# ScalarE's order in the first quarter of a chunk: direct half read first, copy of rotated x behind the third rounding

**Trace summary.** One profiled execution on the slowest core, in us unless ns is written; L12 is line 12 of the kernel. 1 busy time (PEld: TensorE's weight loads), 2 busy tenths in 40 slices (PEclk: granted clock), 3 DMA queues, 4 the chain that ended last, 5 costly groups with the idle time before them and its releaser, 6 DMA issues.

```text
span 1751.6 us, 19606 instructions
## 1 busy us (share of the span) xinstructions
PE 1678.9 (96%) x7304; PEld 867.2 (50%) x7304; DVE 1595.1 (91%) x465; ACT 1069.2 (61%) x1129; POOL 1518.7 (87%) x646
## 2 busy tenths in 40 slices
PE   4799999999999999999999999999999999999997
PEld 2445545545545545545544545545554555455442
DVE  6799999999999999999989999999999999999985
ACT  4566666666666666666666566666566665666641
POOL 5698988989988989988988988988988988889983
PEclk9899999999999999999999999999999999999998
DMA  9555576655576656676655666655766556766532
GB/s 246 139 123 142 144 178 145 149 140 146 145 179 145 148 143 146 145 177 145 148 133 138 161 163 153 145 131 138 176 145 156 144 133 148 173 147 147 123 84 52
DMA packets 77824, 256.71 MB, mean 147 GB/s; under 512 B 14496, under 2 KB 15648, under 8 KB 77600
## 3 DMA queue, kind: packets, MB, share of 16 engines
q1 hardware_dynamic: 76864, 252.24, 59.8%
q10 hardware_dynamic: 864, 3.21, 0.7%
HBM read 137.43 MB, written 0.52 MB: 79 GB/s over the span
## 4 chain that ended last, share of the span: by engine, by line
DVE 32%; issue 19%; ACT 15%; POOL 10%; PE 10%; DMA 10%; SPq 3%; ACTq 0%; DVEq 0%; POOLq 0%
DVE pairs L304 17%; DVE pairs L313 13%; DMA x_fine<-xT 9%; POOL low L248 6%; ACT high L465 5%; PE z L386 5%; PE z L373 5%; POOL pairs L259 4%; ACT coarse_ps L444 3%; ACT relus L483 2%; ACT h_base L476 2%; SPq L200 2%; ACT coarse_ps L458 2%; DVE sums L323 1%; SPq L174 1%
## 5 line engine op out<-in xcount | busy, mean ns | idle before, releaser
L248 POOL TENSOR_TENSOR low<-pairs,high 128x1024 fp32r<-128x1024 f32 x507 | 1204.6, 2396 | 199.8 <-ACT high L465 196.2
L313 DVE TENSOR_TENSOR pairs<-x_fine,coarse_ps 128x3072 f32<-128x3072 f32 (+1 forms) x256 | 988.2, 3863 | 91.3 <-PE z L386 48.9
L386 PE MATMUL z<-pairs,w 128*64 128x512 f32 x4096 | 909.3, 597 | 4.9 <-DVE pairs L313 4.1
L465 ACT ACTIVATE high<-pairs 128x1024 fp32r<-128x1024 f32 x512 | 527.2, 1048 | 361.0 <-DVE pairs L304 353.6
L304 DVE TENSOR_TENSOR pairs<-x_fine,coarse_ps 128x4096 f32<-128x4096 f32 x127 | 560.7, 4415 | 10.8 <-DMA x_fine<-xT 5.8
L386 PEld LDWEIGHTS z<-pairs,w 128*64 128x64 f32 x4096 | 283.5, 137 | 565.7 <-issue 556.7
L373 PE MATMUL z<-high,w_hi 128*128 128x512 f32 x1024 | 418.8, 409 | 19.4 <-POOL low L248 17.2
L373 PE MATMUL z<-high,w_lo 128*128 128x512 f32 x1024 | 404.1, 395 | 0.0
L373 PE MATMUL z<-low,w_hi 128*128 128x512 f32 x1024 | 402.2, 393 | 0.0
L259 POOL TENSOR_TENSOR pairs<-x_fine,h_coarse 128x1024 f32<-128x1024 f32 x132 | 317.9, 2409 | 17.2 <-ACT coarse_ps L458 12.9
L458 ACT ACTIVATE coarse_ps<-h_coarse 128x1024 f32<-128x1024 f32 x224 | 227.9, 1018 | 95.3 <-DVE pairs L313 70.5
(11 more groups left out here) (19 smaller groups left out, 78.7 us busy)
## 6 DMA issues: line engine op xcount, KB each, us to landing
h_coarse<-h_base SPq DMA_DIRECT2D x448, 256.0 KB, 3.6
x_coarse<-xT SPq DMA_DIRECT2D x256, 256.0 KB, 4.9
x_fine<-xT SPq DMA_DIRECT2D x128, 256.0 KB, 4.6
x_fine<-xT SPq DMA_DIRECT2D x64, 512.0 KB, 7.2
pairs<-w1t ACTq DMA_DIRECT2D x4, 512.0 KB, 11.9
w<-w2t ACTq DMA_DIRECT2D x1, 1024.0 KB, 21.7
y<-y_sb SPq DMA_DIRECT2D x8, 64.0 KB
small_sb<-small ACTq DMA_DIRECT2D x1, 65.0 KB, 5.8
```

The costliest lines, as they stand in the source:

```text
L248: nc.gpsimd.tensor_tensor(low1[:, q % PAIRS1, a], pairs1[:, q % PAIRS1, a], high1[:, t % HIGHS].bitcast(fp32), ALU.subtract).then_inc(lo_m ...
L313: nc.vector.tensor_tensor(pairs2[:, g % PAIRS2, 0:n], x_fine[:, c % FINE, 0:n], spread(s, n), ALU.mult).then_inc(pairs_made, 1)
L386: mm = nc.tensor.matmul(z2[F * h:F * h + F, :], w2[:, NA * b + a, :], pairs2[:, g % PAIRS2, a, h * HALF:(h + 1) * HALF], start=(b == 0 and ...
L465: nc.scalar.activation(high1[:, t % HIGHS], pairs1[:, q % PAIRS1, a], ACT.Copy).then_inc(hi_made, 1)
```

**Starting point.**

| what | value |
|---|---|
| median of three runs | 1750.89 us |
| profiled execution, its own time / span | 1753.43 us / 1751.6 us |
| busy: TensorE, VectorE, GpSimd, ScalarE | 1678.9, 1595.1, 1518.7, 1069.2 us |
| shares of the chain that ended last | VectorE 32%, issue 19%, ScalarE 15%, GpSimd 10%, TensorE 10%, DMA 10% |
| of it, `relus` at line 483 / `h_base` at line 476 | 2% / 2% |
| line 483, first and last start | 63.2 us, 1699.4 us (31 chunks apart) |
| start of the hidden half's read in five chunks running | 848.01, 902.10, 956.25, 1008.79, 1061.37 us |
| one quarter on TensorE, no stall in it | layer 1 from 892.94 us, layer 2 ends at 905.69 us |
| layer 1 matmuls after the stall at 908 us | 0.63 us each to 911.94 us, then 0.39 us |
| VectorE's two layer-2 products ahead of the sum | 899.00 us, 7.68 us long |

**Computes.**

```python
def _cin_layer(x0, hidden, W, b, n_fields, h_prev):
    Wr = W.reshape(W.shape[0], n_fields, h_prev)
    z = jnp.einsum('ofh,bef,beh->boe', Wr, x0, hidden) + b[:, None]
    return jax.nn.relu(z)
x0 = jnp.transpose(x, (0, 2, 1))
z1 = _cin_layer(x0, x0, W1, b1, F, F)              # 128 outputs
direct1, nxt = (z1[:, :H1, :], z1[:, H1:, :])      # 64 direct, 64 hidden
hidden1 = jnp.transpose(nxt, (0, 2, 1))
z2 = _cin_layer(x0, hidden1, W2, b2, F, H1)        # 64 outputs
return jnp.sum(jnp.concatenate([direct1, z2], axis=1), axis=-1)
```

**Patch.** In a quarter that begins a chunk, ScalarE reads the direct half ahead of the hidden half, rounds the third tile, and then makes the copy for the next quarter's layer 1. Before, it was: hidden half, copy, third rounding, direct half. The other quarters keep their order. TensorE waits for both reads.

```diff
@@ tensor: squares1(c)
                 if c > 0:
-                    pe.wait_ge(z1_read, c)
+                    pe.wait_ge(direct_made, c)
+                    pe.wait_ge(hidden_made, 2 * c)
                 pe.wait_ge(squares_made, 2 * (c + 1))
@@ scalar
             def read_hidden(c):
-                act.wait_ge(tiles1_used, (c + 1) * L1G * NA)
...
             def read_direct(c):
+                act.wait_ge(tiles1_used, (c + 1) * L1G * NA)
...
-                rd.then_inc(z1_read, 1)
+                rd.then_inc(direct_made, 1)
...
                 if q % L1G == 0 and 0 < q <= NQ:
+                    read_direct(q // L1G - 1)
                     read_hidden(q // L1G - 1)
-                copy1(q + 1)
-                if q < NQ:
-                    round_high(q, 2)
-                if q % L1G == 0 and 0 < q <= NQ:
-                    read_direct(q // L1G - 1)
+                    if q < NQ:
+                        round_high(q, 2)
+                    copy1(q + 1)
+                else:
+                    copy1(q + 1)
+                    if q < NQ:
+                        round_high(q, 2)
                 if q < NQ:
                     round_high(q, 3)
```

More of the change, by code:

```diff
@@ L136, in cin_program @@
         hidden_made = sem("hidden_made")
-        z1_read = sem("z1_read")
+        direct_made = sem("direct_made")
         z2_read = sem("z2_read")
@@ L316, in reduce1 @@
             def reduce1(c):
-                dve.wait_ge(z1_read, c + 1)
+                dve.wait_ge(direct_made, c + 1)
                 nc.vector.reduce_sum(sums[:, 0, c, :], relus[:, 0, :].rearrange("p (b e) -> p b e", e=E),
```

**Effect.** Change in run time: -1.5%.

The kernel after takes 1720.78 us (median of four, 1720.57 to 1721.74) against 1751.24 us before (median of four): ratio 0.9845, 95% interval 0.9826 to 0.9863, some 30 us faster.

The account below looks back on a forecast made before the run. The prediction took ScalarE's order, with the direct read fourth, to bound each chunk's start. VectorE's 0.6 us in 31 chunks, 18 us, cut to 15 by TensorE's floor, came off 1751.24 us: 1736 us, range 1725 to 1748 us.

Parts of the forecast that it names:

- TensorE's stall goes: At a chunk's start, both halves read by 905.8 us instead of 907.9, so nearly all of TensorE's 2.24 us stall goes.
- VectorE's 0.6 us a chunk as the source of the gain: At a chunk's start, VectorE regains about 0.6 of its 1.22 us wait; in 31 chunks 18 us.
- TensorE's floor of 52.3 us a chunk: TensorE's least time per chunk, 4 x 12.75 us for quarters plus 1.3 us for squares; leaves about 15 of 18 us.
- Chunks of 52.5 us gain almost nothing: Chunks already near TensorE's 52.3 us would gain almost nothing, those at 54.1 us more.
- Slower matmuls behind long stalls: After a long TensorE stall, the slower matmuls (0.63 us instead of 0.39 for some 2.7 us) go too.
- The way to a slower time, copy and hidden rows too late: Late copy and hidden rows (1.4 us later) hold VectorE longer; 0.3 us a chunk makes 1760 us; slower by over 0.2%: 0.07.

**Why the forecast had the direction right and the size wrong.**

**The main cause.** TensorE is the engine that binds. Before, it stood still at every chunk's start until ScalarE had read both halves of `z1`, because the second read came fourth in ScalarE's order; 0.5 to 0.8 us in an ordinary chunk, 1.9 to 2.4 us in three; between 80 and 1700 us it has no other stall above 0.2 us. With both reads first, `z1` is free about 1.5 us before TensorE wants it. With TensorE alone made to wait for ScalarE's fourth piece the kernel took 1744.2 us, with VectorE alone made to wait for it 1721.5 us, against 1720.8 us for the change. That shows the cause.

**TensorE's stall goes: right.** The forecast had both halves read just as layer 2's matmuls end, and the stall gone. The trace after has none at thirty of 31 boundaries, and the profile's chain of waits is 87% TensorE instead of 10%. The Trainium skill, page "Perfetto Trace Analysis", section "Optimization Strategy", says that a gap which repeats on the engine that should be saturated can mean too little buffer space. Here the one `z1` was such a place, and reading it earlier was enough to close the gap.

**VectorE's 0.6 us a chunk as the source of the gain: this is the step that failed.** The forecast priced the change by what VectorE gets back, 0.6 us in 31 chunks or 18 us, and gave TensorE's own stall, 31.8 us over the span, no term in the sum. With VectorE's wait put back alone (23.3 us of it) the kernel still took 1721.5 us, and with TensorE's put back alone 1744.2 us. VectorE's waits lie in the slack that it has against TensorE; the term to price was TensorE's stall, and some 30 us came back.

**TensorE's floor of 52.3 us a chunk: the second step that failed.** The forecast let this floor, the least time that TensorE needs for a chunk, cut the 18 us to 15 us, and it was too high by 0.5 us. It took a quarter as 12.75 us, from the first matmul's start to the end that the profile gives for the last, and 1.3 us for the squares. From start to start a quarter is 12.68 us and the squares 1.06 us: 51.78 us a chunk. A run of layer-2 matmuls is listed with 7.09 us, and the next matmul starts 7.02 us after it began; four times this 0.07 us are 0.28 us of the error. The Trainium skill, page "Perfetto Trace Analysis", section "Tensor Engine Instruction (MATMUL, LD_WEIGHTS)", says that the end of a matmul is estimated and not observed; a listed end 0.07 us behind the next start fits that. The squares take 1.30 us from start to start at a boundary behind a 2.24 us stall, where the matmuls that follow ran at the 1.2 GHz level.

The floor's error is 0.52 us x 31 = 16 us, and the forecast missed by 15 us, but that these agree is chance. With the right floor alone its sum would have stayed at VectorE's 18 us, about 1733 us. Only both steps mended give the size: a chunk lasted 52.78 us on average before, 1.0 us over the right floor, and 31 x 1.0 us is 31 us, where some 30 us were measured.

**Chunks of 52.5 us gain almost nothing: wrong, from the error in the floor.** They gave more than half: 23 of 30 chunks lasted 0.79 us over the floor, 18 us together.

**Slower matmuls behind long stalls: right.** They went with the three long stalls. Seven long chunks before (the three that end in such a stall, the three behind them and one more) cost 10 us beyond the ordinary 0.79 us each.

**The way to a slower time, copy and hidden rows too late: did not happen.** The later hidden rows cost nothing that can be seen, as the order of the two reads does not matter (1721.2 us with the hidden half first). The late copy held VectorE's layer-1 products for 4.9 us in five places of the span. 3.6 us of it are at the first boundary, where the chain that ended last does run through it; but the product there starts at 65.10 us, and before, behind the sum, it started at 65.19 us, so nothing was lost by it. The other four are 0.2 to 0.4 us each. Its old place would have been the worse one: with both reads first but the copy ahead of the third rounding the kernel took 1733.9 us, since GpSimd's remainders then come too late for TensorE, which costs it 0.35 us a chunk. So the second half of the change is needed to keep what the first half frees. The copy's move alone was worth 0.33% (1742.4 us beside 1748.1 us).

What stays open: why a few transfers of x land late 13 us before the long stalls (one took 6.45 us where its neighbours took 4.9), and why ScalarE's copy and rounding take 0.13 us less with the rounding first. Neither was tried by itself.

**What to carry to other kernels.**

Price a change by the engine that binds, by its own stall over its own floor, and not by another engine's wait on the same event. Where two engines stand still on one event, hold each back alone to see which of them counts: here one wait was worth 23 us and the other under 1 us. Take the floor of a pipelined engine from start to start over a whole period, and from a period at full clock: 52.3 us a chunk in place of 51.78 us, 1%, hid 16 us of possible gain. In the order of a shared engine, put first the reads that free a buffer of the binding engine, then what feeds it through a third engine, and last what only fills a buffer ahead.

**What the runs showed of the hardware.**

Three stalls of 1.9 to 2.4 us on a TensorE that was otherwise busy were followed by about 3 us of matmuls at the 1.2 GHz level (0.43 us apart instead of 0.23), and stalls up to 1.46 us at the later chunk boundaries were not. With TensorE alone held back, one of 1.94 us again gave a granted clock of 0.83 over 10 us, and one of 1.64 us did not (1.00). With the copy's move alone, one of 1.84 us gave 0.83, and one of 2.02 us did not (1.00), so the length of a stall does not settle it alone. Behind the read of the hidden half, ScalarE's copy into PSUM and its rounding into SBUF took 2.13 us with the copy first (the kernel before) and 2.00 us with the rounding first (the copy moved alone), at all 31 chunk boundaries.
